# Four matrix layers on one core: product 4 begins each step, maxima over partitions come from TensorE, raw blocks leave by SP's queue, layer 3's diagonals are made one step ahead

## The chip, the cores and the metric

The kernel runs on one core of one Trainium2 chip. The metric is device time in microseconds (us). The kernel before was timed three times; one further execution was profiled, and every row below is from that one.

## The reference

Four graph layers follow each other over one adjacency matrix `adj` (4096 x 4096, entries 0 or 1, symmetric, diagonal 1) and features `x` (4096 x 256). Each layer normalizes, multiplies by a scaled adjacency and by weights, and adds the result to `x`.

```
deg = max(sum(adj != 0, -1), 1)
h = relu(layernorm(x)); x = x + leaky_relu(A0 @ concat(h[:2048] @ wr, h[2048:] @ wd) + b0)
h = relu(layernorm(x)); x = x + (A1 @ h) @ W1.T + b1
h = relu(layernorm(x)); x = x + tanh((A2 @ h) @ W2.T + b2)
h = relu(layernorm(x)); x = x + relu((A3 @ h + h) @ W3 + b3)
```

`A0`, `A1` and `A2` are `adj`, with or without one more identity, scaled by inverse roots of the degrees on both sides; `A3` is `(adj + I) / deg`.

## The kernel before

**Layer 0** reads `adj` once from HBM, 64 pieces of 1 MB. ScalarE turns each into 8-bit numbers, which stay in SBUF (`field`), with row sums for the degrees. TensorE multiplies each row block as it arrives into three of eight column chunks (`acc(0)` to `acc(2)` in banks 0 to 5) and, in bursts, into partial sums of the other five (`partial_bank`, bank 6). Bank 7 is `input_bank`. When the stream has ended, TensorE finishes chunks 3 to 7, with accumulators in banks 6/7 and 2/3 by turns, and between these matmuls turns each finished chunk back (`untranspose`, eight transposes of 128x128). For a chunk, ScalarE copies the accumulator (`copy_pooled`), GpSimd adds the stored partial sums (`add_partials`), and `untranspose` waits for both.

Behind that runs the row work of chunk pair `b`: VectorE scales (`scale`, a bank into `update`), ScalarE bends (`bend`), VectorE adds `x` and takes moments (`add_update`), GpSimd takes an inverse root (`rsqrt`), VectorE makes the scales (`norm_scales`), ScalarE normalizes (`normalize`). `t_upper`/`t_both` on VectorE and `t_high_upper`/`t_high_both` on ScalarE then write the operands of the next layer over the 8-bit matrix. Before chunks 0 and 1 of row pairs are overwritten (`b` = 0 and 2), four blocks of 1 MB each must be in HBM (`room_for_t`): two slabs and two raw blocks, stored by GpSimd's queue (`spill_raw`), which first needs the diagonals taken out (`remove_diagonal`).

**Layers 1 to 3** use a scheme with seven products of half size, 1 to 7, in four steps per layer. `ORDER` says in which order the products of a step run, `BANK_OF` which bank each fills; product 3 fills bank 2, and product 6, always last, adds to the same bank. A product is 32 matmuls of 512 columns. Inside product 6 stands the first half of the projection of the step (`project(layer, i, 0)`, 24 matmuls), and inside the first product of the next step, after 9 of its 16 places (18 matmuls), the second half. For that second half VectorE has to add the last sum from bank 2 (`last_sum`), empty the projection's bank (`scale`) and make the low part (`low`), in this order. At the start of a layer the first products are cut, and the projection stands behind 16 matmuls. In layer 3 each product ends with 8 matmuls of 128 columns on diagonals that VectorE makes (`make_diags`), in two buffers by turns.

Each engine runs its instructions in the order written, and waits on counters (`wait_ge`); SP and GpSimd issue nearly all DMAs the same way. Maxima over partitions are needed twice: of the first weights (`wmax`), early in layer 0, and of the later weights and the degrees (`maxes`) after the stream; from the second follow the scales of every later layer.

Of the kernel before, what the change touches and what calls it, by code (L numbers as in the profile page):

```python
# [39 lines left out]
ORDER = (3, 4, 7, 2, 1, 5, 6)  # L40
# [50 lines left out]
def build(nc, x_in, adj, wr, wd, b0, w1t, b1, w2t, b2, w3, b3, out):  # L91
    ctx = ExitStack()
    with ctx:
# [112 lines left out]
        deg_bits = sb("deg_bits", [P, T], I32)  # L206
# [9 lines left out]
        maxes = sb("maxes", [P, 4], F32)  # L216
# [5 lines left out]
        power = sb("power", [P, T], F32)  # L222
# [5 lines left out]
        newton_a = sb("newton_a", [P, T], F32)  # L228
        newton_b = sb("newton_b", [P, T], F32)
# [14 lines left out]
        partial_bank, input_bank = bank[6], bank[7]  # L244

# [21 lines left out]
        wmax_part_made = sem("wmax_part_made")  # L267
        wmax_made = sem("wmax_made")
        diag_added = sem("diag_added")
# [10 lines left out]
        maxes_part_made = sem("maxes_part_made")  # L280
        maxes_made = sem("maxes_made")
# [77 lines left out]
        def _(sp):  # L359
            sp.dma_start(x_pairs[:, 0], x_in_pairs[0]).then_inc(x_pair_in[0], 16)  # L360
            for k in range(2 * T):
# [8 lines left out]
                if k == 1:  # L370
                    sp.dma_start(x_pairs[:, 1], x_in_pairs[1]).then_inc(x_pair_in[1], 16)
# [48 lines left out]

            for i in range(NC):
                for s in range(2):
                    if i < NC - 1 or s == 0:
                        store_x(0, i, s)
                    if i < NC - 1:
                        load_x(0, i + 1, s)
            store_x(0, NC - 1, 1)
# [39 lines left out]
        def _(pool):  # L467
            pool.memset(ident[:, :], 0.0).then_inc(pool_step, 1)
            pool.memset(power[:, :], -0.5)
# [6 lines left out]
            pool.wait_ge(wmax_part_made, 1)  # L476
            pool.partition_all_reduce(wmax[:, 0:1], wmax_part[:, 0:1], P,
                                      bass.bass_isa.ReduceOp.max).then_inc(wmax_made, 1)
            pool.wait_ge(pool_step, 2)

            for j in range(T):
# [4 lines left out]
                if j == T - 1:  # L486
                    pool.wait_ge(deg_made, 1)
                    pool.tensor_tensor(dinv[:, :], deg[:, :], power[:, :], ALU.pow).then_inc(dinv_made, 1)  # L488
                    pool.wait_ge(maxes_part_made, 2)
                    pool.partition_all_reduce(maxes[:, :], maxes_part[:, :], P, bass.bass_isa.ReduceOp.max) \  # L490
                        .then_inc(maxes_made, 1)
# [34 lines left out]
            def spill_raw(c):  # L526

                pool.wait_ge(diag_removed, 2 * c + 2)
                spill(c, 3, quarter(c, 0, 0))
                spill(c, 4, quarter(c, 1, 1))  # L530
                for b, (side, half) in enumerate(((0, 1), (1, 0))):
                    pool.dma_start(raw_dram[c, b], quarter(c, side, half)).then_inc(raw_spilled[c], 16)

# [17 lines left out]
            load_partials(STREAMED)  # L551
            for ch in range(STREAMED):
                remove_diagonal(ch)
                if ch == 1:
                    spill_raw(0)
# [806 lines left out]
```

## Time and profile before

| | |
|---|---|
| time, median of 3 (range) | 1004.29 us (1003.66 to 1004.94) |
| profiled execution | 1002.93 us, span 1001.1 us |
| mean granted clock of TensorE | 0.985 |
| busy share of the span | TensorE 93%, VectorE 52%, ScalarE 32%, GpSimd 18% |

The span runs from the first to the last instruction of the profiled execution; its time holds 1.8 us more. In the rows, PE is TensorE, PEld its weight loads, DVE is VectorE, ACT is ScalarE, POOL is GpSimd, and SPq the DMA issues of SyncE. L791 is line 791 of the listing. In square brackets stands how long the engine sat idle before the instruction, and what ended that; "issue" is a wait that the profile can't put a name to.

### The profile page before, as it was taken

To read this page: it belongs to the slowest core of one execution; us is meant where nothing else is said; L and a number is where in the kernel's file an instruction comes from. 1 tells how busy PE (TensorE), PEld (TensorE's weight loads), DVE (VectorE), ACT (ScalarE), POOL (GpSimd) and SP (SyncE) were. 2 spreads that over 40 slices of the span, in tenths; PEclk is the share of its full clock that TensorE was granted. 3 is DMA by queue.
4 is the path that set the end of the run, shared out by engine and by line. 5 is a ranking of instruction groups with operands and counts; after the bars stand their busy time and mean duration, and the time that the engine had idled before them with its cause. 6 is when DMAs were issued, how large, how long until landed. Compare 5 with 4: busy or idle time off the path is not lost.

```text
span 1001.1 us, 12340 instructions
## 1 busy us (share of the span) xinstructions
PE 928.1 (93%) x4832; PEld 468.8 (47%) x4832; DVE 515.8 (52%) x1208; ACT 322.3 (32%) x439; POOL 175.7 (18%) x202
## 2 busy tenths in 40 slices
PE   1789999999688999999999999999999989999896
PEld 1445555544344444454545454544454554544544
DVE  5555555536786766667656345463727250321314
ACT  5677777632443313122123122131403110100001
POOL 1011101026334101010111022121311122121100
PEclk9989999999798999999999999999999999999999
DMA  9999999946764584644272366453631546354421
GB/s 362 357 363 388 379 372 359 335 151 218 299 221 172 166 348 160 254 150 186 68 271 103 132 250 228 147 193 144 222 137 64 212 172 226 127 178 159 138 73 43
DMA packets 64826, 213.40 MB, mean 213 GB/s; under 512 B 4352, under 2 KB 43008, under 8 KB 44288
## 3 DMA queue, kind: packets, MB, share of 16 engines
q1 hardware_dynamic: 54752, 170.14, 47.4%
q0 software_dynamic: 6208, 38.80, 9.7%
q10 hardware_dynamic: 3808, 3.67, 1.1%
q8 instruction: 38, 0.62, 0.2%
q14 instruction: 20, 0.16, 0.0%
HBM read 159.65 MB, written 52.95 MB: 212 GB/s over the span
## 4 chain that ended last, share of the span: by engine, by line
PE 77%; DMA 7%; DVE 7%; issue 4%; ACT 3%; POOL 2%; SPq 0%; DVEq 0%; POOLq 0%; ACTq 0%
PE bank L791 57%; PE bank L655 11%; PE bank L741 6%; DMA arena<-in_adj 5%; ACT field L863 2%; PE bank L801 1%; DMA raw_blocks<-field 1%; PE bank L648 1%; DVE arena L1164 1%; DVE arena L1243 1%; DMA field<-s_slabs 1%; PE bank L639 1%; POOL dinv L488 1%; DVE arena L1178 0%; DVE stats L1023 0%
## 5 line engine op out<-in xcount | busy, mean ns | idle before, releaser
L791 PE MATMUL bank<-field 128*128 128x512 fp8e4 x2688 | 590.1, 379 | 10.9 <-DVE arena L1243 7.8
L791 PEld LDWEIGHTS bank<-field 128*128 128x128 f16 x2688 | 261.2, 98 | 319.1 <-issue 14.8
L655 PE MATMUL bank<-field 128*128 128x512 fp8e4 x1024 | 234.5, 388 | 0.0
L655 PEld LDWEIGHTS bank<-field 128*128 128x128 f16 x1024 | 102.4, 100 | 118.4 <-issue 9.9
L1243 DVE TENSOR_TENSOR arena<-bank,arena 128x512 f32<-128x512 f32 x48 | 33.2, 691 | 206.2 <-PE bank L801 99.5
L863 ACT ACTIVATE field<-arena,tiny 128x2048 fp8e4<-128x2048 f32 x64 | 127.9, 1999 | 32.6 <-DMA arena<-in_adj 32.4
L956 ACT ACTIVATE arena<-arena,pooled_unit 128x512 f16<-128x512 f32 x48 | 33.3, 718 | 179.3 <-DVE arena L1243 114.9
L950 ACT COPY arena<-bank 128x512 f32<-128x512 f32 x36 | 20.5, 586 | 214.9 <-PE bank L801 133.2
L916 ACT ACTIVATE arena<-arena,ln_bias,ln_scale 128x256 f32<-128x256 f32 x96 | 49.8, 589 | 77.1 <-DVE ln_bias L1192 71.3
L1248 DVE SCALAR_TENSOR_TENSOR arena<-arena,pooled_unit 128x512 f16<-128x512 f32 x48 | 36.0, 770 | 66.4 <-ACT arena L956 66.4
L741 PE MATMUL bank<-slots,arena 128*128 128x256 f16 x576 | 67.0, 273 | 1.0 <-DVE arena L1248 1.0
L741 PEld LDWEIGHTS bank<-slots,arena 128*128 128x128 f16 x576 | 56.2, 98 | 12.7 <-DVE arena L1248 1.3
L1164 DVE SCALAR_TENSOR_TENSOR arena<-bank,out_scale,slots 128x256 f32<-128x256 f32 x124 | 51.3, 476 | 10.5 <-PE bank L741 10.5
L610 POOL TENSOR_TENSOR field<-field,slots 128x512 fp8e4<-128x512 fp8e4 x28 | 30.6, 1094 | 148.1 <-DMA field<-s_slabs 147.8
L549 POOL TENSOR_TENSOR root<-radicand,power 128x4 f32<-128x4 f32 x24 | 27.1, 1130 | 155.2 <-DVE radicand L1183 155.2
L604 POOL TENSOR_TENSOR field<-field,ident 128x512 fp8e4<-128x512 fp8e4 x24 | 30.4, 1267 | 104.2 <-DMA field<-s_slabs 104.2
L485 POOL TENSOR_TENSOR field<-field,ident 128x128 fp8e4<-128x128 fp8e4 x32 | 13.5, 423 | 169.1 <-ACT field L863 158.6
L1180 DVE TENSOR_TENSOR arena<-arena 128x1024 f32<-128x1024 f32 x24 | 29.4, 1223 | 11.7 <-ACT arena L905 7.9
L524 POOL DMA_DIRECT2D s_slabs<-field x28 | 15.5, 555 | 111.9 <-DVE field L1108 51.2
L1023 DVE BATCH_NORM_STATS2 stats<-arena 128x6 f32<-128x256 f32 x96 | 33.7, 414 | 0.8
L648 PE MATMUL bank<-slots 128*128 128x256 f16 x192 | 24.8, 281 | 9.2 <-DVE slots L1037 9.2
L1043 DVE TENSOR_TENSOR radicand<-rowsum 128x2 f32<-128x2 f32 x16 | 2.6, 161 | 57.8 <-ACT field L863 57.8
(109 smaller groups left out, 602.3 us busy)
## 6 DMA issues: line engine op xcount, KB each, us to landing
arena<-in_adj SPq DMA_DIRECT2D x64, 1024.0 KB, 7.0
field<-s_slabs SPq DMA_DIRECT2D x60, 1024.0 KB, 4.8
s_slabs<-field POOLq DMA_DIRECT2D x28, 1024.0 KB, 5.3
x_between_layers<-arena SPq DMA_DIRECT2D x24, 512.0 KB, 3.4
arena<-x_between_layers SPq DMA_DIRECT2D x24, 512.0 KB, 5.5
arena<-in_x SPq DMA_DIRECT2D x8, 512.0 KB, 4.3
raw_blocks<-field POOLq DMA_DIRECT2D x4, 1024.0 KB, 13.9
field<-raw_blocks SPq DMA_DIRECT2D x4, 1024.0 KB, 6.5
```

Of the source, the lines that this page charges most:

```text
L610: pool.tensor_tensor(at, at, odd_diag[:, i % 2, side], ALU.subtract, saturate=False) \
L648: last = nc.tensor.matmul(input_bank[:, b * C:(b + 1) * C], hT[:, h, k, b, :], w_in[:, i // (T // 4), w, k, :], start=(k == 0 and h + w == ...
L655: done = nc.tensor.matmul(bank_[:, :], g[:, j, s, c * P:(c + 1) * P], columns(ch, j), start=(first and s == 0), stop=(last and s == 1))
L741: done = nc.tensor.matmul(y, pooled_parts[:, p, k, q * P:(q + 1) * P], w_proj[:, 3 - layer, w, k, :], start=(k == 0 and p + w == 0), stop= ...
L791: done = nc.tensor.matmul(bank[BANK_OF[k]][:, :], t_at(layer, b)[:, T_PLACE[k], q, h, :], rhs[:, CHUNKS[layer - 1][b] * CT + q, :], start= ...
L863: nc.scalar.activation(dst, src, ACT.Identity, bias=tiny[:, 0:1], scale=-CODE if h == j // H else CODE, accum_out=rowsum[:, j, h:h + 1], s ...
L916: last = nc.scalar.activation((g_low if s else g_top)[:, q, :], x[:, s, q, :], ACT.Relu, bias=ln_bias[:, q:q + 1], scale=ln_scale[:, q:q + 1])
L956: nc.scalar.activation(pooled_parts[:, 0, k, :], src[:, :], ACT.Copy, scale=pooled_unit[:, 1:2]) \
L1023: last = V.bn_stats(stats[:, q, :], tiles[:, q, :])
L1164: last = V.scalar_tensor_tensor(update[:, q, :], y, out_scale[:, layer, t:t + 1], bias[:, layer, :], ALU.mult, ALU.add)
L1243: V.tensor_tensor(dst[:, :], ins[0], ins[1], op).then_inc(sum_made, 1)
L1248: V.scalar_tensor_tensor(pooled_parts[:, 1, k, :], src[:, :], pooled_unit[:, 1:2], pooled_parts[:, 0, k, :], ALU.mult, ALU.subtract).then_ ...
```

## The change

- `ORDER` begins with 4, then 3. Product 4 fills bank 3, so the bank wait of the first product of a step is now on ScalarE's copy of product 4 in the step before (`sum_copied`), not on `last_sum`. ScalarE copies 4 before 3.
- Both maxima over partitions are made by TensorE: it transposes the column of partial maxima into one row (or four), VectorE reduces the row, and a small matmul with `power` (all -0.5) spreads the result over the partitions; VectorE reads it from the bank. TensorE waits for VectorE's last read (`pooled_unit_made`) before it starts chunk 3, whose accumulators lie in the same banks.
- `spill_raw` moves from GpSimd to SP, with both calls ahead of or between the first stores and loads of `x`. GpSimd's `load_partials(3)` goes behind the first three `remove_diagonal`.
- ScalarE copies chunks 3 and 4 before `t_high_both`. SP loads the second pair of `x` one piece later.
- In layer 3 `make_diags(i + 1)` stands at the end of step `i`, no longer in step `i + 1`.

```
-ORDER = (3, 4, 7, 2, 1, 5, 6)
+ORDER = (4, 3, 7, 2, 1, 5, 6)
...
+        wmax_all = partial_bank[:, P:P + 1]
+        maxes_all = input_bank[:, P:P + 4]
...
-                if k == 1:
+                if k == 2:
                     sp.dma_start(x_pairs[:, 1], x_in_pairs[1]).then_inc(x_pair_in[1], 16)
...
+            def spill_raw(c):
+
+                sp.wait_ge(diag_removed, 2 * c + 2)
+                sp.dma_start(s_dram[3 - 1, c], quarter(c, 0, 0)).then_inc(spilled[3, c], 16)
+                sp.dma_start(s_dram[4 - 1, c], quarter(c, 1, 1)).then_inc(spilled[4, c], 16)
+                for b, (side, half) in enumerate(((0, 1), (1, 0))):
+                    sp.dma_start(raw_dram[c, b], quarter(c, side, half)).then_inc(raw_spilled[c], 16)
+
+            spill_raw(0)
             for i in range(NC):
                 for s in range(2):
                     if i < NC - 1 or s == 0:
                         store_x(0, i, s)
                     if i < NC - 1:
                         load_x(0, i + 1, s)
+                    if i == 0 and s == 0:
+                        spill_raw(1)
...
-                    pool.wait_ge(maxes_part_made, 2)
-                    pool.partition_all_reduce(maxes[:, :], maxes_part[:, :], P, bass.bass_isa.ReduceOp.max) \
-                        .then_inc(maxes_made, 1)
...
-            load_partials(STREAMED)
             for ch in range(STREAMED):
                 remove_diagonal(ch)
-                if ch == 1:
-                    spill_raw(0)
+            load_partials(STREAMED)
             rsqrt(0)
             add_partials(3)
             remove_diagonal(3)
-            spill_raw(1)
...
+                    if j == T - 2:
+                        pe.wait_ge(maxes_part_made, 2)
+                        nc.tensor.transpose(input_bank[0:4, 0:P], maxes_part[:, :], ident[:, :]).then_inc(maxes_turned, 1)
+            pe.wait_ge(maxes_diag_made, 1)
+            nc.tensor.matmul(maxes_all[:, :], power[0:4, :], maxes_diag[0:4, :], start=True, stop=True).then_inc(maxes_made, 1)
...
                 if ch == STREAMED:
                     pe.wait_ge(partial_copied, len(units))
+                    pe.wait_ge(pooled_unit_made, 2)
...
                 if k == 6:
-                    pe.wait_ge(sum_copied, 3 * g_ + 1)
+                    pe.wait_ge(sum_copied, 3 * g_ + 2)
...
                 elif k == 4:
-                    pe.wait_ge(sum_copied, 3 * (g_ - 1) + 2)
+                    pe.wait_ge(sum_copied, 3 * (g_ - 1) + 1)
...
                 bend(2 * b)
+                if b < 2:
+                    copy_pooled(3 + b)
                 if b > 0:
                     t_high_both(b - 1)
-                if b < 2:
-                    copy_pooled(3 + b)
                 bend(2 * b + 1)
...
+            dve.wait_ge(maxes_turned, 1)
+            after(V.tensor_reduce(maxes_row[0:4, :], input_bank[0:4, 0:P], AX.X, ALU.max))
+            V.tensor_scalar(maxes_diag[0:4, :], ident[0:4, 0:4], maxes_row[0:4, 0:1], None, ALU.mult).then_inc(maxes_diag_made, 1)
+            dve.wait_ge(maxes_made, 1)
+            V.tensor_scalar(w_unit[:, 0, :], maxes_all[:, 0:3], -2.0 * 2.0 ** -14, 1e-30, ALU.mult, ALU.max)
+            V.tensor_scalar(pooled_unit[:, 0:1], maxes_all[:, 3:4], -4.0, 2.0, ALU.mult, ALU.add).then_inc(pooled_unit_made, 1)
+            dve.wait_ge(pooled_unit_made, 1)
+            V.reciprocal(pooled_unit[:, 1:2], pooled_unit[:, 0:1]).then_inc(pooled_unit_made, 1)
...
-                    if layer == 3 and i > 0:
-                        make_diags(i)
...
                     low(g_, 0, 1, sum_12)
                     low(g_, 0, 0, sum_11)
+                    if layer == 3 and i < NC - 1:
+                        make_diags(i + 1)
                     low(g_, 1, 0, sum_21)
```

TensorE's instructions across the border of two steps of layer 1 (L791 and L805 are products, L741 and L755 the projection, `waits` the counters waited for) were, before:

```order
L791 MATMUL bank2<-field 128x512 x10
L791 MATMUL bank2<-field 128x512 [waits sum_made,block_in11]
L791 MATMUL bank2<-field 128x512 x17
L741 MATMUL bank4<-slots,arena 128x256 [waits y_read,pooled_lo]
L741 MATMUL bank4<-slots,arena 128x256 x11
```

They are now:

```order
L805 MATMUL bank2<-field 128x512 x10
L805 MATMUL bank3<-field 128x512 [waits sum_copied,block_in22]
L805 MATMUL bank3<-field 128x512 x17
L755 MATMUL bank4<-slots,arena 128x256 [waits y_read,pooled_lo]
L755 MATMUL bank4<-slots,arena 128x256 x11
```

The tail of product 6 is followed by another bank and another counter; the projection stands where it stood.

GpSimd's instructions after the stream (L488 is the power for `dinv`, L490 the maxima, L494 and L500 the partial sums out and in, L521 `remove_diagonal`, L524 and L532 the stores of `spill_raw`, L549 `rsqrt`) were, before:

```order
L488 TENSOR_TENSOR dinv<-deg,power 128x32 [waits deg_made]
L490 ISA
L490 ISA maxes<-maxes_part 128x4 [waits maxes_part_made]
L494 DMA partial_sums<-arena 128x512 [waits partial_copied]
L500 DMA arena<-partial_sums 128x512 [waits partial_stored0]
L500 DMA arena<-partial_sums 128x512 [waits partial_stored1]
L521 ISA
L521 TENSOR_TENSOR field<-field,ident 128x4x128 [waits streamed] x2
L524 DMA s_slabs<-field 128x8192 [waits diag_removed]
L524 DMA s_slabs<-field 128x8192
L532 DMA raw_blocks<-field 128x8192 x2
L521 TENSOR_TENSOR field<-field,ident 128x4x128 [waits streamed]
```

They are now:

```order
L505 TENSOR_TENSOR dinv<-deg,power 128x32 [waits deg_made]
L508 DMA partial_sums<-arena 128x512 [waits partial_copied]
L535 TENSOR_TENSOR field<-field,ident 128x4x128 [waits streamed] x3
L514 DMA arena<-partial_sums 128x512 [waits partial_stored0]
L514 DMA arena<-partial_sums 128x512 [waits partial_stored1]
L555 TENSOR_TENSOR root<-radicand,power 128x4 [waits var_made]
```

The maxima and the unnamed instructions around them (L490 ISA, L521 ISA) are gone, and so are the four stores; the three `remove_diagonal` stand in one piece.

## Rows read from the trace of the kernel before

**Rows 1.** The page: TensorE's busy time and that of the others

```profile
PE 928.1 (93%) x4832; PEld 468.8 (47%) x4832; DVE 515.8 (52%) x1208; ACT 322.3 (32%) x439; POOL 175.7 (18%) x202
```

**Rows 2.** Busy time by stretch: stretch, us, PE, PEld, DVE, ACT, POOL, clock, DMA, GB/s

```profile
760.00:1001.00 241.00, 225.31 (x1303) 117.53 (x1301) 72.95 (x128) 27.15 (x43) 38.99 (x36) 1.00 0.40 139
```

**Rows 3.** TensorE's waits by releaser: us in total, times, longest

```profile
PE bank L699 <- issue: 18.3, 4, 9.2
...
PE bank L791 <- DVE arena L1243: 7.8, 9, 0.9
PE bank L801 <- DVE arena L1263: 3.6, 2, 1.8
PE bank L791 <- issue: 2.8, 2, 1.9
PE bank L801 <- DVE slots L1263: 1.8, 1, 1.8
```

**Rows 4.** The timeline at a border of two steps in layer 1: start, us, what

```profile
425.34 4.05 PE L791 MATMUL bank<-field 128*128 128x512 fp8e4 x18 [0.87 <-DVE arena L1243]
426.69 0.74 DVE L1248 SCALAR_TENSOR_TENSOR arena<-arena,pooled_unit 128x512 f16<-128x512 f32 x1
```

**Rows 5.** The timeline at the start of layer 3

```profile
754.51 3.61 PE L791 MATMUL bank<-field 128*128 128x512 fp8e4 x16 [1.95 <-issue]
755.90 0.74 DVE L1248 SCALAR_TENSOR_TENSOR arena<-arena,pooled_unit 128x512 f16<-128x512 f32 x1
```

**Rows 6.** The timeline of VectorE late in a step of layer 3

```profile
809.63 1.47 DVE L1248 SCALAR_TENSOR_TENSOR arena<-arena,pooled_unit 128x512 f16<-128x512 f32 x1 [5.07 <-ACT arena L956]
```

**Rows 7.** The timeline around the second maxima, after the stream

```profile
223.58 2.06 ACT L896 COPY arena<-bank 128x512 f32<-128x512 f32 x4 [2.00 <-PE bank L655]
224.37 0.39 POOL L490 PARTITION_ALL_REDUCE maxes<-maxes_part  x1 [6.07 <-issue]
224.87 0.17 DVE L1138 TENSOR_SCALAR w_unit<-maxes 128x3 f32<-128x3 f32 x1 [6.19 <-POOL maxes L490]
225.12 0.16 DVE L1140 RECIPROCAL pooled_unit<-pooled_unit 128x1 f32<-128x1 f32 x1
235.57 2.14 POOL L521 TENSOR_TENSOR field<-field,ident 128x512 fp8e4<-128x512 fp8e4 x2 [7.60 <-issue]
```

**Rows 8.** The timeline of the end of layer 0

```profile
238.34 1.07 ACT L896 COPY arena<-bank 128x512 f32<-128x512 f32 x2 [6.07 <-PE bank L655]
245.03 1.06 PE L699 MATMUL bank<-ident,arena 128*128 128x128 f32 x8 [2.03 <-issue]
253.07 0.69 DVE L1204 SCALAR_TENSOR_TENSOR field<-arena 128x512 f32<-128x512 f32 x1 [4.71 <-DMA raw_blocks<-field]
257.55 1.23 DVE L1212 TENSOR_TENSOR field<-arena 128x1024 f32<-128x1024 f32 x1 [0.57 <-ACT arena L916]
263.73 1.22 DVE L1180 TENSOR_TENSOR arena<-arena 128x1024 f32<-128x1024 f32 x1
270.89 0.16 DVE L1191 TENSOR_TENSOR ln_scale<-root,g_scale 128x4 f32<-128x4 f32 x1 [2.01 <-POOL root L549]
271.17 1.23 DVE L1180 TENSOR_TENSOR arena<-arena 128x1024 f32<-128x1024 f32 x1
274.36 0.69 DVE L1204 SCALAR_TENSOR_TENSOR field<-arena 128x512 f32<-128x512 f32 x1
278.83 1.22 DVE L1212 TENSOR_TENSOR field<-arena 128x1024 f32<-128x1024 f32 x1 [0.57 <-ACT arena L916]
287.87 1.22 DVE L1180 TENSOR_TENSOR arena<-arena 128x1024 f32<-128x1024 f32 x1
301.68 1.94 PE L699 MATMUL bank<-ident,arena 128*128 128x128 f32 x8 [4.81 <-issue]
```

**Rows 9.** DMA issues by line: size of each, median us to landing

```profile
raw_blocks<-field POOLq DMA_DIRECT2D x4, 1024.0 KB, 13.9
```

**Rows 10.** The timeline of SP's queue at the end of layer 0

```profile
266.55 0.37 SPq L394 DMA_DIRECT2D arena<-in_x  x1
```

## What the change will do to the time

> **What bounds the kernel now.** I read the page first, for which engine is full; then the busy time by stretch, for where that engine is not; then its waits by releaser; then the timeline at the places where they fall. TensorE is busy 928 of 1001 us, the next engine 516 [rows 1]. So a microsecond is won only where TensorE waits, or where it is made to wait no longer by work on a chain behind it. After layer 0 it is almost full: from 760 us on it idles 15.7 of 241 us, of which the three borders and three diagonals below are 8.0, at a clock of 1.00 [rows 2]. The waits by releaser [rows 3] name what is left. Nine times it waits 0.87 us for L1243, the `last_sum` that empties bank 2 at the border of two steps. Two waits of L791 without a name, 2.8 us together, are the starts of layers 2 and 3. Three waits of 1.8 us are for the diagonals of layer 3. And four waits before transposes (L699), 18.3 us in all, lie at the end of layer 0, where the chain runs through row work on VectorE, ScalarE and GpSimd, and TensorE comes too early whatever it does.
>
> **Borders of steps.** Product 4 opens the step in bank 3, whose reader is ScalarE's copy of four products ago, so the 0.87 us go. What is late next is the projection behind 18 matmuls, which needs VectorE's sum, scaling and low part; their start is tied to the end of product 6 and does not move. TensorE is free at 424.47, 18 matmuls at 4.05 us (0.22 each) take it to 428.5, and the low part ends at 427.43 [rows 4]. The cover is 1.1 us; without it the stall would only move 4 us on. Nine borders give 7.8 us. At the start of layer 2 the same wait is 2.8 - 1.95 = 0.85 us, and goes. At the start of layer 3 VectorE makes the first diagonals ahead of the last sum, and the change leaves them there: TensorE would be free at 752.56, its 16 matmuls end at 756.1, but the low part ends only at 756.64 [rows 5]. Of 1.95 us some 0.65 come back; 1.3 are won.
>
> **Diagonals one step ahead.** The three waits of 1.8 us go, 5.4 us [rows 3]. The three operations that make them now stand before the low part that in step 0 comes after 5.07 us of idle time [rows 6]; a wait of 1.8 us says that they are shorter than that, so they cost nothing. If that idle time were gone, they would delay the projection inside product 6 by as much as they won.
>
> Together these are 7.8 + 0.85 + 1.3 + 5.4 = 15.4 us; none depends on the other parts.
>
> **The maxima.** The second all-reduce itself takes 0.39 us, but GpSimd stands still 6.07 us before it and 7.60 us before the next ordinary operation, with nothing in the profile that it waits for [rows 7]; an unnamed instruction stands at both places in its order, and is gone now. That is 13.7 us in which `remove_diagonal`, and behind it the stores of the raw blocks, are held up. The Trainium skill, GPSIMD Engine Reference, section 4.1, gives a reduction over partitions to GpSimd, which speaks against this part; section 2.1 of the same page says that the first call of freshly loaded code costs about 6 us without a visible instruction. The two idle times agree with the second. By the first alone the exchange would be 0.39 us against what TensorE pays next, a loss of 0.8, the raw blocks would leave no sooner, and the whole gain would be 14.6 us.
>
> On TensorE the new way adds a transpose and a small matmul (0.13 us each, an eighth of the 1.06 us at 245.03 [rows 8]) and a wait until VectorE has read the bank: from L1138 to the end of L1140 it takes 0.41, and each of four hand-overs some 0.11, as from L490's end to L1138 [rows 7]. That is 1.1 us; I take 1.2, between the 0.4 of the reads alone and the 2.0 for which TensorE waited at 245.03. TensorE does not wait elsewhere here, so its chunk 3 ends 1.2 us later.
>
> The first maxima are costed at nothing. They release the first weights sooner, but the stream's first matmuls need the degrees of the second pair of row blocks, whose pieces come at the old pace. A gain of up to the 6.07 us of the second call can't be excluded; a loss is, since the second pair of `x` still arrives ahead of the fourth piece, with whose row sums its step on VectorE ends.
>
> **The end of layer 0.** Here I replay the chain with the durations of its rows. The stream ends at 223.6 [rows 7]. Two diagonals at 2.14 us the pair put SP's four stores at 225.8. Before, the same four could be issued at 237.7 and released VectorE's L1204 (`t_upper(0)`) at 253.07, 15.4 us later [rows 7, 8]; so they land by 241.2. That is no longer the last wait: it is now the row work of chunk 1. Chunk 3 is copied at 238.34 + 1.2 = 239.5 for 1.07 us, the bend has as many elements (another 1.07), and `add_update(1)` begins at 241.6. From such an addition to L1204 it takes 3.2 us (271.17 to 274.36), so `t_upper(0)` starts at 244.8, 8.2 us sooner [rows 8].
>
> `t_both(0)` follows 4.5 us later as before, at 249.3. But its casts now stand behind the copy of chunk 4. TensorE, 1.2 us late, reaches the fourth transposes at 244.2 (I take it that GpSimd's additions for chunk 3, with no stores ahead of them now, end before), and 0.9 us and 30 matmuls of 0.22 later ends chunk 4, at 251.7; the copy takes it to 252.8. Of the 6.2 us of `t_both(0)` (257.55 to 263.73) 5.0 remain after its first addition: it ends at 257.8. The partial sums that GpSimd now adds at that moment may stretch it: the second `t_both`, beside which GpSimd does that, takes 9.0 us (278.83 to 287.87) instead of 6.2. I take half of the 2.8, so `add_update(2)` starts at 259.3, not 263.73. Its wait of 2.01 us for GpSimd's root (270.89) goes, since the partial sums ahead of the root are done 10 us sooner; `add_update(3)` comes 5.1 us of work and a bend of 1.1 later, at 265.6 instead of 271.17. From there on the rows repeat themselves: two halves of layer 0's last row work, each ended by ScalarE or VectorE, with TensorE waiting at 301.68 [rows 8]. So it continues **5.6 us** sooner into layer 1. Ends of this term: nothing, if `x` arrives late (below), and 8.2, the advance of `t_upper(0)`.
>
> **Sum.** 15.4 + 5.6 = 21.0 us. The profiled execution took 1002.93, so 981.9; the median of the runs is 1.4 us above it, so 983.3.
>
> **The rivals.** *SP's queue.* The second store and load of `x` now stand on SP behind four more megabytes, which wait for the diagonal of chunk 3. Before, the load was issued at 266.55 and `add_update(3)` began 4.6 us after it [rows 8, 10]. For it: raw blocks took 13.9 us to land [rows 9]. Against it: the first four megabytes are gone before the second four start, while before both lay in the queues together. If the load is issued no sooner than 266.55, the 5.6 us are lost: 988.9.
>
> *The row work is shorter than replayed.* Neither `t_both` is stretched, since GpSimd's additions fall elsewhere: 1.4 + 2.8 us more, 979.1. The 18.3 us of waits [rows 3] leave room for it; that both additions are released by the same copies speaks against it.
>
> *The border stall only moves.* If the cover of 1.1 us fails, because VectorE comes to the last sum later, the nine waits come back before the projection: 991.1. The rows at 424 show VectorE ready there.
>
> *Slower.* SP's stores go one after the other at the 13.9 us of the rows, from 225.8 to 281.4. Then `t_upper(0)` starts 28.3 us later than before, and the kernel takes 1004.3 + 28.3 - 15.4 = 1017. It decides from a landing at 268.5 on (253.07 + 15.4). The 15.4 us for four stores at once before speak against it.
>
> *Nothing.* The stalls of TensorE are given back elsewhere, for example because the weights' loads or the slabs' arrival bind at once: 1004. Against it speaks that TensorE is at a clock of 1.00 there and that its waits by releaser name no weights and no slab among the long ones [rows 2, 3].
>
> **How the numbers follow.** Chances: replay 0.63 (980 to 986), SP's queue 0.15 (989), shorter row work 0.10 (979), border stall moved 0.06 (991), slower 0.03, nothing 0.03. The predicted time is the replay's, 983.3. The range from 977 to 990 holds the first three, 0.88 of the chance, with the first maxima's possible gain in part. Within 0.2% (2 us), about what a measurement of this kernel can tell from no change, lies only the last case: faster 0.94, same 0.03, slower 0.03.
>
> **What would show it.** In the profile after, the waits of L791's successor for the last sum are gone, and no new wait stands before the projection except 0.6 us at the start of layer 3; the waits for diagonals are gone; GpSimd has no idle time without a name after the stream; `t_upper(0)` starts near 245 and waits for no DMA; the transposes that stood at 301.68 stand near 296; TensorE idles about 1 us before chunk 3, and now also before the transposes of chunk 5, where it comes too early, off the path. The prediction is wrong if the load of `x` is issued after 262, if the projection waits at each border, or if layer 1 starts less than 3 us sooner.

## The result, and the profile after

The changed kernel takes 981.3 us (median of four runs, 976.91 to 982.65), the kernel before on the same chip 1004.62. The ratio is 0.9761, with a 95% interval of 0.9729 to 0.9794: 24 us less, between 21 and 27. The profiled execution took 982.02 us, its span is 980.2. Products are now L805, the projection is L755, matmuls of chunks L658, `untranspose` L712.

The page after [rows 1], and a late stretch of layers 2 and 3 (columns as in [rows 2]):

```profile
PE 927.6 (95%) x4838; PEld 470.3 (48%) x4838; DVE 518.1 (53%) x1211; ACT 322.5 (33%) x439; POOL 174.4 (18%) x192
```

```profile
745.00:980.00 235.00, 226.78 (x1322) 119.57 (x1320) 77.78 (x136) 28.20 (x44) 39.32 (x36) 0.99 0.41 146
```

TensorE does the same work in 21 us less span; in these stretches, which begin close to the start of layer 3, it idles 8.2 of 235 us, where it idled 15.7 of 241. Its waits by releaser (us in total, times, longest) answer to [rows 3]:

```profile
PE bank L712 <- issue: 11.0, 3, 4.9
...
PE bank L755 <- DVE arena L1268: 1.7, 2, 1.0
PE bank L658 <- DVE pooled_unit L1157: 0.6, 1, 0.6
...
PE bank L805 <- POOL field L607: 0.2, 1, 0.2
```

No product waits for the last sum and no diagonal matmul (L815) for its diagonal. Of the two waits of L755, the 1.0 at the very end was there before; the other is new, at the start of layer 3. Next, the timeline at a border of two steps in layer 1 [rows 4], and at projections of layer 3 [rows 5]:

```profile
370.18 2.78 PE L755 MATMUL bank<-slots,arena 128*128 128x256 f16 x24
...
417.72 6.21 PE L805 MATMUL bank<-field 128*128 128x512 fp8e4 x28
...
422.26 0.74 DVE L1268 SCALAR_TENSOR_TENSOR arena<-arena,pooled_unit 128x512 f16<-128x512 f32 x1
...
423.76 2.78 PE L755 MATMUL bank<-slots,arena 128*128 128x256 f16 x24
...
746.09 2.79 PE L755 MATMUL bank<-slots,arena 128*128 128x256 f16 x24 [0.68 <-DVE arena L1268]
...
803.25 2.78 PE L755 MATMUL bank<-slots,arena 128*128 128x256 f16 x24
...
859.96 2.78 PE L755 MATMUL bank<-slots,arena 128*128 128x256 f16 x24
```

The low part ends at 423.0 and the projection starts at 423.76 without a wait. From second half to second half of the projection a step of layer 1 takes 53.58 us, one of layer 3 56.71. The same marks before:

```profile
374.61 2.78 PE L741 MATMUL bank<-slots,arena 128*128 128x256 f16 x24
...
429.23 2.78 PE L741 MATMUL bank<-slots,arena 128*128 128x256 f16 x24
...
816.14 2.78 PE L741 MATMUL bank<-slots,arena 128*128 128x256 f16 x24
...
875.86 2.78 PE L741 MATMUL bank<-slots,arena 128*128 128x256 f16 x24
```

These are 54.62 and 59.72. So a border gave 1.04, not the 0.87 of the wait's row, and a diagonal 59.72 - 56.71 - 1.04 = 1.97, not 1.80. The rows show where the 0.17 is. The 28 products at 417.72 have a row of 6.21 us, to 423.93, and yet the projection behind them starts at 423.76 with no wait: a row of matmuls ends 0.17 us later than the next starts. Idle time is counted from that end, so a wait's row is 0.17 us shorter than the time that the stall takes. The timeline around the second maxima [rows 7] is now:

```profile
225.56 0.38 PE L700 MATMUL bank<-maxes_diag,power 4*128 4x4 f32 x2
225.66 2.05 ACT L911 COPY arena<-bank 128x512 f32<-128x512 f32 x4 [2.11 <-PE bank L658]
225.72 3.22 POOL L535 TENSOR_TENSOR field<-field,ident 128x512 fp8e4<-128x512 fp8e4 x3 [1.28 <-PE bank L658]
226.54 2.32 PE L658 MATMUL bank<-field 128*128 128x512 fp8e4 x10 [0.61 <-DVE pooled_unit L1157]
...
228.70 1.04 PE L712 MATMUL bank<-ident,arena 128*128 128x128 f32 x8
```

GpSimd takes the diagonals out as soon as the stream's last matmul ends; its 13.7 us without a name are gone. In the kernel before, the first transposes behind the copy and the last transposes of layer 0 were:

```profile
225.54 1.04 PE L699 MATMUL bank<-ident,arena 128*128 128x128 f32 x8
...
321.27 1.07 PE L699 MATMUL bank<-ident,arena 128*128 128x128 f32 x8 [2.28 <-issue]
```

From the first copy to the first transposes of TensorE it is 3.04 us instead of 1.96, and the copy itself starts 0.11 later behind the matmul: the exchange costs TensorE 1.2 us. Last, the timeline of the end of layer 0 [rows 8, 10]:

```profile
228.77 2.26 SPq L436 DMA_DIRECT2D raw_blocks<-field  x2
...
243.56 2.25 DVE L1200 TENSOR_TENSOR arena<-arena 128x1024 f32<-128x1024 f32 x1 [3.02 <-ACT arena L918]
...
247.88 0.69 DVE L1224 SCALAR_TENSOR_TENSOR field<-arena 128x512 f32<-128x512 f32 x1
...
252.35 1.22 DVE L1232 TENSOR_TENSOR field<-arena 128x1024 f32<-128x1024 f32 x1 [0.57 <-ACT arena L931]
...
254.32 2.49 POOL L522 TENSOR_TENSOR arena<-arena 128x512 f32<-128x512 f32 x2 [4.86 <-ACT arena L911]
...
255.65 2.25 DVE L1236 TENSOR_TENSOR field<-field 128x1024 f16<-128x1024 f32 x1 [1.47 <-ACT field L946]
...
257.93 2.00 DVE L1239 TENSOR_TENSOR field<-arena 128x512 f32<-128x512 f32 x1
...
261.83 1.22 DVE L1200 TENSOR_TENSOR arena<-arena 128x1024 f32<-128x1024 f32 x1
262.15 0.38 SPq L403 DMA_DIRECT2D arena<-in_x  x1
...
267.79 1.22 DVE L1200 TENSOR_TENSOR arena<-arena 128x1024 f32<-128x1024 f32 x1 [0.86 <-ACT arena L918]
...
279.58 1.94 PE L712 MATMUL bank<-ident,arena 128*128 128x128 f32 x8 [4.91 <-issue]
...
298.29 1.94 PE L712 MATMUL bank<-ident,arena 128*128 128x128 f32 x8 [4.75 <-issue]
...
317.87 1.07 PE L712 MATMUL bank<-ident,arena 128*128 128x128 f32 x8 [1.30 <-issue]
```

`t_upper(0)` (L1224) waits for no DMA. In this execution the stream ended 2.08 us later than in the profiled one of before (225.66 against 223.58 for the first copy); counted from there, `t_upper(0)` starts 7.3 us sooner and the last transposes, at 317.87 where they stood at 321.27, 5.5 us sooner.

### The profile page after: what moved, and what is told of

The parts are those of the page before. It is cut to its first block, busy times and chain, and to the rows that moved or that the text cites. A ratio compares the mean times of both kernels' runs of the same rounds, so it can differ in the third digit from the quotient of the medians.

```text
span 980.2 us, 12347 instructions
## 1 busy us (share of the span) xinstructions
PE 927.6 (95%) x4838; PEld 470.3 (48%) x4838; DVE 518.1 (53%) x1211; ACT 322.5 (33%) x439; POOL 174.4 (18%) x192
## 4 chain that ended last, share of the span: by engine, by line
PE 83%; DMA 6%; DVE 6%; ACT 3%; issue 2%; POOL 0%; DVEq 0%; SPq 0%; ACTq 0%
PE bank L805 58%; PE bank L658 15%; PE bank L755 6%; DMA arena<-in_adj 6%; ACT field L878 2%; PE bank L815 1%; PE bank L651 1%; PE bank L712 1%; DVE arena L1184 1%; PE bank L642 1%; DMA field<-s_slabs 1%; DVE stats L1038 1%; DVE arena L1200 1%; DVE field L1236 0%; DVE field L1239 0%
## 5 line engine op out<-in xcount | busy, mean ns | idle before, releaser
L805 PE MATMUL bank<-field 128*128 128x512 fp8e4 x2688 | 588.9, 379 | 0.2 <-POOL field L607 0.2
L805 PEld LDWEIGHTS bank<-field 128*128 128x128 f16 x2688 | 261.8, 98 | 306.2 <-POOL field L607 1.0
L658 PE MATMUL bank<-field 128*128 128x512 fp8e4 x1024 | 234.9, 388 | 0.7 <-DVE pooled_unit L1157 0.6
L658 PEld LDWEIGHTS bank<-field 128*128 128x128 f16 x1024 | 102.2, 100 | 119.0 <-issue 10.3
L755 PE MATMUL bank<-slots,arena 128*128 128x256 f16 x576 | 67.0, 273 | 1.7 <-DVE arena L1268 1.7
L555 POOL TENSOR_TENSOR root<-radicand,power 128x4 f32<-128x4 f32 x24 | 33.6, 1400 | 171.8 <-DVE radicand L1203 171.8
L755 PEld LDWEIGHTS bank<-slots,arena 128*128 128x128 f16 x576 | 56.2, 98 | 13.6 <-DVE arena L1268 2.5
L607 POOL TENSOR_TENSOR field<-field,ident 128x512 fp8e4<-128x512 fp8e4 x24 | 28.1, 1174 | 103.8 <-DMA field<-s_slabs 103.8
L502 POOL TENSOR_TENSOR field<-field,ident 128x128 fp8e4<-128x128 fp8e4 x32 | 13.7, 428 | 182.8 <-ACT field L878 182.8
L1200 DVE TENSOR_TENSOR arena<-arena 128x1024 f32<-128x1024 f32 x24 | 30.4, 1265 | 15.6 <-ACT arena L920 7.9
L642 PE MATMUL bank<-ident,slots 128*128 128x128 f32 x64 | 11.4, 306 | 26.3 <-DVE field L1079 18.5
L538 POOL DMA_DIRECT2D s_slabs<-field x24 | 13.2, 549 | 99.9 <-DVE field L1125 55.9
```

The source lines that it names most:

```text
L555: pool.tensor_tensor(root[:, :], radicand[:, :], power[:, 0:CT], ALU.pow).then_inc(root_made, 1)
L658: done = nc.tensor.matmul(bank_[:, :], g[:, j, s, c * P:(c + 1) * P], columns(ch, j), start=(first and s == 0), stop=(last and s == 1))
L755: done = nc.tensor.matmul(y, pooled_parts[:, p, k, q * P:(q + 1) * P], w_proj[:, 3 - layer, w, k, :], start=(k == 0 and p + w == 0), stop= ...
L805: done = nc.tensor.matmul(bank[BANK_OF[k]][:, :], t_at(layer, b)[:, T_PLACE[k], q, h, :], rhs[:, CHUNKS[layer - 1][b] * CT + q, :], start= ...
L1200: V.tensor_tensor(xs, update[:, :, :], xs, ALU.add).then_inc(x_made, 1)
```

## The experiments

Because the end of the stream moves, every trace is cut at the same two marks: the first copy of the finished chunks (four in one row of ScalarE), and the last transposes of layer 0 before TensorE is full. The stretches are to the first mark, between the two, and from the second to the end of the span. "Dip" marks a trace in which the clock of TensorE fell behind the second mark (told with the first experiment). The last column is the median of the timed runs; the kernel before had 1005.04 beside the first four, 1003.62 beside the second four, 1004.59 beside the last four.

| kernel | stream | end of layer 0 | layers 1 to 3 | us |
|---|---|---|---|---|
| before | 223.58 | 97.69 | 679.83 | 1004.62 |
| changed | 225.66 | 92.21 | 662.33 | 981.3 |
| e1 steps only | 220.61 | 97.28 | 664.01 (dip) | 986.1 |
| e2 layer 0 only | 222.58 | 92.22 | 679.80 | 998.59 |
| e3 diagonals back | 223.35 | 92.22 | 670.03 (dip) | 988.27 |
| e4 pair one piece sooner | 224.89 | 92.22 | 662.39 | 981.95 |
| e5 second maxima by GpSimd | 224.18 | 100.71 | 662.41 | 989.97 |
| e6 raw blocks by GpSimd | 222.26 | 94.50 | 662.34 | 984.83 |
| e7 copies behind the casts | 225.88 | 91.74 | 662.48 | 980.83 |
| e8 first diagonals sooner | 226.85 | 92.25 | 661.40 | 980.68 |
| e9 first maxima by GpSimd | 226.44 | 93.53 | 664.13 (dip) | 982.54 |
| e10 e7 and e8 together | 224.81 | 91.30 | 661.69 | 979.63 |
| e11 changed, again | 223.59 | 92.25 | 662.36 | 981.36 |
| e12 e5, loads first | 224.15 | 101.58 | 664.17 (dip) | 991.22 |

**Only the order and the diagonals.** The kernel before with this, and with the counters, the place of the projection and the order of ScalarE's copies that belong to it:

```
-ORDER = (3, 4, 7, 2, 1, 5, 6)
+ORDER = (4, 3, 7, 2, 1, 5, 6)
...
-                    if layer == 3 and i > 0:
-                        make_diags(i)
...
+                    if layer == 3 and i < NC - 1:
+                        make_diags(i + 1)
```

> The kernel before with only the order of products (4 first) and the diagonals one step ahead; layer 0 as before. If the idle times of the rows are the whole price of a stall, it gains 15.4 us (about 989.2). If a stall also costs the refilling of TensorE's pipeline, as the distance between equal places of two steps says (54.62 us before, 53.59 after in layer 1; 59.72 and 56.71 in layer 3), it gains 9 x 1.03 + 3 x 1.98 + 0.98 + 1.43 = 17.6 us (about 987.0). If both parts lean on each other, it gains clearly less than either.

It took 986.1 us (983.66 to 987.44), ratio 0.9813 (0.9784 to 0.9843): 18.8 us less, which is nearer to the sum with refills. The layers lost 15.8 us of span, not 17.5, and the missing 1.7 have a place. In the four microseconds behind the last transposes of layer 0 the windows of e1 and of the changed kernel (columns as in [rows 2]) read:

```profile
318.00:322.00 4.00, 4.00 (x16) 1.95 (x17) 1.90 (x6) 1.69 (x4) 2.95 (x4) 0.62 0.30 121
```

```profile
318.00:322.00 4.00, 4.00 (x23) 2.24 (x23) 1.90 (x6) 1.71 (x4) 2.93 (x4) 1.00 0.31 125
```

The granted clock is 0.62 against 1.00, a mixture of 1.2 and 2.4 GHz, and 16 matmuls are done instead of 23. From the last transposes to the first projection of layer 1 it takes 45.33 us in e1, e3, e9 and e12, and 43.64 or 43.65 in the ten other traces, whose clock stays at 1.00 there: the dip costs 1.7 us. Without it e1's layers take 662.3, as those of the changed kernel. e3 runs the changed kernel's instructions up to layer 3 and has the dip too, so no edit here brings it about. Ahead of it TensorE had waited 2.60 us for the transposes in these four traces, and 1.30 to 2.28 in the ten (e1 first, then the windows of 10 us ahead of it, of e1 and of the changed kernel):

```profile
317.89 1.07 PE L699 MATMUL bank<-ident,arena 128*128 128x128 f32 x8 [2.60 <-issue]
```

```profile
300.00:310.00 10.00, 10.00 (x44) 4.31 (x43) 8.03 (x10) 3.83 (x6) 2.91 (x4) 0.90 0.52 191
```

```profile
300.00:310.00 10.00, 10.00 (x39) 4.16 (x37) 8.03 (x10) 3.84 (x6) 2.89 (x4) 0.78 0.51 192
```

The longer wait comes from the clock too: TensorE got 44 matmuls done at a mean of 0.90, and 39 at 0.78, while the transposes come 19.58 us behind those before them in both kernels; so it stood there sooner in e1. Where the lower clock falls ahead of the transposes, it costs nothing, since TensorE has to wait for them in any case.

**Only layer 0.** The changed kernel with the order and the diagonals of before (the diff above, reversed).

> The changed kernel with the order of products and the diagonals as before: all of the change in layer 0 alone. If the changed start of layer 0 is what ends the stream 2.1 us later in the changed kernel's trace, the gain is about 3.4 us (1001.2) and the stream's end lies near 225.7. If that is a difference between one execution and the next, the gain is about 5.5 us (999.1) on the mean of runs, and the stream's end lies anywhere between 223 and 226.

It took 998.59 us (996.45 to 1000.72), ratio 0.9933 (0.991 to 0.9955): 6.7 us less. The stretch between the marks is the changed kernel's to 0.01 us, the layers are those of before, and the stream ended 3.1 us sooner than in the changed kernel's trace though its code is the same there. So the two halves add up (18.8 + 6.7 = 25.5, against 24 with its interval of 21 to 27), and the 2.1 us are scatter.

**Diagonals back.** The changed kernel with `make_diags(i)` again at the place of before.

> The changed kernel with make_diags at its old place in layer 3. Three waits of TensorE for the diagonals come back: 5.4 us by the idle times, 5.9 us by the distance of steps, so about 987. If VectorE's later operations in the step were pushed onto the path by the move, less than 5 us.

988.27 us (987.41 to 990.25), ratio 0.9833 (0.9808 to 0.9859). The three waits of 1.80 are back. Of the 7.7 us more in the layers 1.7 are the dip; 6.0 remain, 2.0 for each wait (a step of layer 3 takes 58.68 us, in the changed kernel 56.71).

**Second pair of `x` one piece sooner**, as before the change:

```
-                if k == 2:
+                if k == 1:
                     sp.dma_start(x_pairs[:, 1], x_in_pairs[1]).then_inc(x_pair_in[1], 16)
```

> The changed kernel with the second pair of x loaded one piece earlier, as before. If that load is what ends the stream later, the stream ends near 223.7 and the time is about 979.3. If the place of the load does not matter, the time is within 1.5 us of the changed kernel's 981.3 and the stream's end scatters.

981.95 us (981.17 to 984.38); nothing moved.

**Second maxima by GpSimd again**, in the changed kernel:

```
+                    pool.wait_ge(maxes_part_made, 2)
+                    pool.partition_all_reduce(maxes_diag[:, :], maxes_part[:, :], P, bass.bass_isa.ReduceOp.max) \
+                        .then_inc(maxes_made, 1)
...
-            pe.wait_ge(maxes_diag_made, 1)
-            nc.tensor.matmul(maxes_all[:, :], power[0:4, :], maxes_diag[0:4, :], start=True, stop=True).then_inc(maxes_made, 1)
```

> The changed kernel with the second maxima made by GpSimd's all-reduce again (the first stay on TensorE); raw blocks still on SP's queue. If the standstills of GpSimd around the all-reduce are what held the raw blocks, t_upper(0) starts near 253 again and most of the 5.5 us is lost: about 986. If SP's queue alone is what matters, the time stays near 981.

989.97 us (989.1 to 992.17), ratio 0.9862 (0.9838 to 0.9886): 8.7 us more than the changed kernel, and the stretch between the marks is 8.5 longer. The timeline of e5, GpSimd first:

```profile
224.97 0.39 POOL L508 PARTITION_ALL_REDUCE maxes_diag<-maxes_part  x1 [5.62 <-issue]
...
233.05 4.18 POOL L539 TENSOR_TENSOR field<-field,ident 128x512 fp8e4<-128x512 fp8e4 x3 [7.06 <-issue]
...
248.25 2.48 POOL L526 TENSOR_TENSOR arena<-arena 128x512 f32<-128x512 f32 x2 [8.68 <-DMA arena<-partial_sums]
...
250.83 0.69 DVE L1219 SCALAR_TENSOR_TENSOR field<-arena 128x512 f32<-128x512 f32 x1 [6.55 <-DMA raw_blocks<-field]
...
250.83 1.94 PE L711 MATMUL bank<-ident,arena 128*128 128x128 f32 x8 [7.23 <-issue]
...
262.63 2.25 DVE L1231 TENSOR_TENSOR field<-field 128x1024 f16<-128x1024 f32 x1 [3.52 <-ACT field L944]
```

The standstill is back on both sides of the call (5.62 and 7.06), and its price is more than the whole gain of layer 0: the other edits there, left alone with it, make the stretch 3.0 us longer than before. The prediction's chain is one half of the price: `t_upper(0)` (L1219) waits 6.55 us for the raw blocks again and starts 26.65 us after the first mark, 4.4 later than in the changed kernel. The other half is GpSimd's partial sums. Their loads go out behind the diagonals and the raw blocks, the additions for chunk 3 wait 8.68 us for them and end at 250.7. Behind them GpSimd's next diagonal and root are late too, and `t_both(0)` begins another 2.0 later. TensorE waits 7.23 us for the same additions, chunk 4 comes late, and ScalarE's casts, which now stand behind the copy of chunk 4, keep VectorE waiting for 3.52 us, where it was 1.47. These three, 4.4, 2.0 and 2.1, are the 8.5. The maxima on TensorE with the rest of layer 0 as before were not run, so how much they are worth alone is not shown.

**GpSimd's loads first.** e5 with `load_partials(STREAMED)` ahead of the first three diagonals, as before the change.

> The experiment with the second maxima on GpSimd, and GpSimd's loads of chunk 3's partial sums ahead of the first three diagonals again, as in the kernel before. With the loads behind them the stretch from the copy of the first chunks to the last transposes was 100.7 us, 3.0 more than in the kernel before, and TensorE waited 7.2 us for chunk 3's partial sums. Theory: those 3 us come from the loads, which stand behind GpSimd's standstill; so the stretch is 97.7 or less and the time some 987 us. Rival: they come from another part (SP's queue, order of copies), and the stretch stays near 100.7, 990 us.

991.22 us (990.73 to 992.62), ratio 0.9869 (0.9856 to 0.9883), and 101.58 us between the marks: the theory falls. With the loads first, TensorE's wait of 7.23 us before the transposes of chunk 3 is gone, but no time is won by it. The raw blocks still hold `t_upper(0)` (6.79 us of waiting, 28.4 us after the first mark), and the timeline shows another loss behind it:

```profile
275.64 1.22 DVE L1195 TENSOR_TENSOR arena<-arena 128x1024 f32<-128x1024 f32 x1 [4.71 <-DMA arena<-in_x]
```

`add_update(3)` starts 51.5 us after the first mark, before it was 47.6 [rows 7, 8]; it waits 4.71 us for the load of `x` on SP's queue, which goes out 47.0 us after the mark, before it was 43.0. That is the prediction's first rival, which it had priced at 5.6.

**Raw blocks by GpSimd again.** The changed kernel with `spill_raw` on GpSimd, behind the second and the fourth diagonal:

```
-            spill_raw(0)
             for i in range(NC):
...
                 remove_diagonal(ch)
+                if ch == 1:
+                    spill_raw(0)
```

> The changed kernel with the raw blocks stored by GpSimd's queue again, at their old places; maxima on TensorE. If the standstills were the cause, the stores still leave at 228 and the time is within 2.5 us of 981.3 (GpSimd issues eight stores of 0.53 us, of which four lie ahead of a root that the path waits for). If SP's queue is the cause, it loses 5 us or more: about 987.

984.83 us (980.92 to 985.84), ratio 0.9811 (0.9784 to 0.9837), 2.3 us longer between the marks. `t_upper(0)` starts 21.95 us after the first mark, in the changed kernel 22.22: the blocks are in time from either queue. What comes late is GpSimd's second root, for the row work of chunk 1 (VectorE, e6):

```profile
249.35 0.16 DVE L1219 TENSOR_TENSOR ln_scale<-root,g_scale 128x4 f32<-128x4 f32 x1 [1.58 <-POOL root L560]
```

The second four stores stand right ahead of that root in GpSimd's queue; it starts at 248.28, where they end. So SP's queue is worth some 2 us, but by freeing GpSimd, not by storing sooner.

**Copies of chunks 3 and 4 behind the casts**, as before the change (`copy_pooled(3 + b)` after `t_high_both(b - 1)`).

> The changed kernel with ScalarE's copies of chunks 3 and 4 behind t_high_both, as before. By replay VectorE then ends t_both(0) near 258.7 instead of 261.8, but GpSimd's additions, and behind them the root for chunk 2, come 4 us later: the two nearly cancel, within 1.5 us of 981.3. If the copy ahead is what the layer's end lives by, it loses 3 us or more, and TensorE waits 3 us more for the transposes of chunk 4.

980.83 us (976.5 to 982.4), ratio 0.9761 (0.9729 to 0.9792); 0.5 us less between the marks. The timeline of VectorE in e7:

```profile
254.91 1.23 DVE L1236 TENSOR_TENSOR field<-field 128x1024 f16<-128x1024 f32 x1 [0.51 <-ACT field L946]
...
256.17 0.69 DVE L1239 TENSOR_TENSOR field<-arena 128x512 f32<-128x512 f32 x1
...
265.89 0.16 DVE L1211 TENSOR_TENSOR ln_scale<-root,g_scale 128x4 f32<-128x4 f32 x1 [1.98 <-POOL root L555]
...
267.51 1.23 DVE L1200 TENSOR_TENSOR arena<-arena 128x1024 f32<-128x1024 f32 x1 [1.26 <-DMA arena<-in_x]
```

With the copy late, GpSimd's additions fall behind `t_both(0)` instead of beside it; it takes 6.2 us, not 9.5. Then VectorE waits 1.98 for the root and 1.26 for `x`, and of the 3.3 us only 0.5 are left. This edit of the change is worth nothing.

**Layer 3's first diagonals inside layer 2's last step:**

```
-                    if layer == 3 and i == 0:
-                        make_diags(0)
...
+                    if layer == 2 and i == NC - 1:
+                        make_diags(0)
```

> The changed kernel with the first diagonals of layer 3 made inside the last step of layer 2, ahead of its last low part, where VectorE has 5 us idle, instead of ahead of the last sum. The wait before the projection at the start of layer 3 (0.7 us by the changed kernel's rows) goes, and nothing else moves: 0.7 to 1.0 us faster, about 980.4. If the idle time is not there, the projection inside product 6 comes later and nothing is won.

980.68 us (977.95 to 982.32), ratio 0.9763 (0.9737 to 0.979). In time this can't be told from the changed kernel; in its trace the projection at the start of layer 3 has no wait, and the layers take 661.40 instead of 662.33 to 662.48: 0.9 less.

```profile
746.39 2.78 PE L755 MATMUL bank<-slots,arena 128*128 128x256 f16 x24
```

**First maxima by GpSimd again**, the rest as changed.

> Only the first maxima (of the first weights) go back to GpSimd's reduction; all else is the changed kernel. Theory: this part is worth nothing, since the first weights, though ready 2.7 us later (in the traces before and after they end at 16.06 and 13.33), only start a first product whose successors wait for the degrees, and the first matmuls of the stream lie 0.4 us apart (25.69 and 25.33): the time stays within 1.5 us of the changed kernel's 981.3. Rival: the 6 us bound of the prediction holds in part, and the stream ends 2 us or more later: 983.3 or more. In the trace the first theory wants the first chunk's copy between 220.6 and 226.9, the spread of the profiled runs so far.

982.54 us (981.47 to 985.89), ratio 0.9786 (0.9769 to 0.9803); the stream's end is in the spread of the others. The stretch behind it is 1.3 us longer, and here too it is `x`:

```profile
265.54 0.38 SPq L403 DMA_DIRECT2D arena<-in_x  x1
...
269.88 1.22 DVE L1197 TENSOR_TENSOR arena<-arena 128x1024 f32<-128x1024 f32 x1 [2.16 <-DMA arena<-in_x]
```

The load is issued 39.1 us after the first mark, in the changed kernel 36.5. It waits for a store of `x` ahead of it to land; that store is issued 24.7 us after the mark in e9 and 24.8 in the changed kernel, and the load follows 14.4 us behind it in e9, 11.7 in the changed kernel. How an edit at 10 us would do that at 265 no row shows; that it is scatter of the DMAs is likely, not shown.

**The changed kernel again, and both small edits.**

> The changed kernel again, to see how far the end of the stream moves from run to run. If the 2.1 us by which its stream ended later than that of the kernel before are scatter, the copy of the first chunks starts anywhere from 220 to 227 us in its trace, while the stretch from there to the last transposes of layer 0 stays at 92.2 us and the rest at 662.3; the median lies within 1.5 us of 981.3. If they belong to the change, it starts near 225.7 again.

> The changed kernel with two edits of the earlier experiments together: layer 3's first diagonals made inside layer 2's last step (0.9 us less from layer 1's start to the end in its trace), and the copies of chunks 3 and 4 back behind the operands of the layer (0.5 us less from the stream's end to layer 1's start). If both hold, the trace has 91.7 us from the copy of the first chunks to the last transposes of layer 0 and 661.4 from there to the end, and the time is some 980.0 us, 1.3 less than the changed kernel; if either was scatter, 0.5 to 0.9 less, or nothing.

The changed kernel took 981.36 us (980.01 to 986.83), ratio 0.978 (0.9758 to 0.9802). Its stream ended at 223.59, and the two stretches are as in its first trace to 0.04 us. So the 2.1 us are scatter. With e7's and e8's edits it took 979.63 us (976.28 to 980.99), ratio 0.9742 (0.9723 to 0.9762). That is the lowest median here, 1.7 us below the changed kernel's beside it, of which the traces show 1.6 (92.25 - 91.30 and 662.36 - 661.69); the two intervals still overlap.

## Why the prediction was right

The prediction was 983.3 us (977 to 990); the median is 981.3. Its likeliest case, the replay, is what happened. Point by point:

- **Borders, diagonals, starts of layers.** The mechanism holds at each place: product 4 opens without a wait, the low part is done before the projection, and at the start of layer 3 0.68 us come back where 0.65 were said. The size was short. The sum was 15.4; layers 1 to 3 took 679.83 and now 662.33, 17.5 less, with both ends of the layers at the same marks. The step that was mis-sized is the price of a stall, taken as the wait in its row, which leaves out 0.17 us: nine borders at 1.04 are 9.4 (7.8 said), three diagonals at 1.97 5.9 (5.4), and the other 2.2 are the starts of layers 2 and 3 (2.15). e1 and e3 give the same once the dip is taken out (17.5, and 6.0 for the diagonals). That 2.1 us is the distance of the prediction from the result.
- **End of layer 0.** 5.6 were said, 5.5 measured (97.69 - 92.21). Counted in the frame of before, that is, less 2.08: `t_upper(0)` at 245.8 (244.8 said), `add_update(2)` at 259.75 (259.3), `add_update(3)` at 265.7 (265.6), the transposes of 301.68 at 296.2 (296). That the end came out so close is in part luck, since the steps within were off both ways. `t_upper(0)` came 1.0 late because `add_update(1)` too ran beside GpSimd's additions: L1200 at 243.56 took 2.25 us, and 1.22 at 261.83. `t_both(0)` took 9.5 us from its first addition, and 6.2 in e7, which has neither the copy ahead of the casts nor GpSimd's work beside it. Of these 3.3 us 1.0 is the wait for the casts (1.47 at L1236, 0.51 in e7), where the replay had 2.3, and 2.3 are the stretching, where the prediction took 1.4: L1236 took 2.25 beside GpSimd's additions (1.23 in e7), and L1239 2.00 beside the diagonal that follows them (0.69 in e7), which the prediction did not name. The Trainium skill, SBUF — State Buffer, "Who interferes with whom", says that a VectorE instruction with two inputs in SBUF and a GpSimd instruction that reads SBUF exclude each other; the rows agree.
- **The exchange on TensorE** cost the 1.2 us said, and it stands in the stretch already. GpSimd's standstill was 13.7 us of idle time; brought back alone (e5) it costs 8.5 of the path. The Trainium skill, GPSIMD Engine Reference, section 2.1, gives about 6 us to the first call of freshly loaded code; 5.62 in e5 agrees. The 7.06 behind the call, which that section does not name, come on top, so of the two idle times only the first speaks for it. By section 4.1 alone, GpSimd for reductions over partitions, layer 0 would have gained nothing and the time been 1004.3 - 14.6 = 989.7; the runs with TensorE's maxima speak against it.
- **First maxima at nothing.** The first weights are done sooner; the stream's first matmuls are not. In the changed kernel:

```profile
12.05 1.28 DVE L1095 SCALAR_TENSOR_TENSOR slots<-arena,wmax,slots 128x1024 f16<-128x1024 f32 x1
...
25.33 1.06 PE L658 MATMUL bank<-field 128*128 128x512 fp8e4 x2
```

  Before, the same two stood at 14.78 and 25.69. Of 2.7 us 0.4 are left at the first matmul, and e9 agrees.
- **The rivals.** SP's queue lost, but narrowly: the load went out at 262.15, 260.1 in the frame of before, where 262 was named as the limit. With an issue 2.6 us later from the first mark (e9) the addition started 1.3 later (43.4 instead of 42.1), so the margin was about 1.3 us; in e7 it was the binding wait, and in e12 it cost 4.71 us. The row work was not shorter than replayed, the border stall did not move on, and the stores did not go one after the other: no operation on VectorE waits for them.

Nearly three quarters of the 24 us (17.5) come from 14 stalls of 0.8 to 2 us on a full TensorE, and 5.5 from the end of layer 0, where the other edits win nothing without the second maxima on TensorE (e5). What stays open is whether the end of the stream moved: it lies between 220.6 and 226.9 in 14 traces, so a shift of a microsecond or two would not show. The timed difference leaves no need for one, being that of the two stretches behind it (5.5 + 17.5 = 23.0, against 23.3 between the medians).

## What to carry to other kernels

On a full engine a stall of under 1 us is worth its row and a little more, here 0.17 us, so measure a border from a mark in one step to the same mark in the next, and count such borders before larger idle times elsewhere. A small reduction on GpSimd must be priced with the standstill before the call and after it, and with what is queued behind it there. Where runs scatter more than an edit is worth, cut the traces at marks that don't depend on what scatters: six traces gave 92.21 to 92.25 us for a stretch whose kernels scattered by 3 to 7 us.

## What was not expected of the hardware

- A stall of TensorE takes 0.17 us more than the idle time in its row, at both kinds of place (0.87 and 1.04, 1.80 and 1.97): where no stall follows, the row of the matmuls ends 0.17 us after the next one has started (423.93 and 423.76).
- The lower clock cost nothing ahead of a wait and 1.7 us behind it. In four traces the granted clock was 0.64 to 0.67 over the 4 us from the start of the last transposes; in these four it had been higher over the 19.6 us ahead of them (a mean of 0.91, against 0.85 to 0.90 in the ten others) and TensorE had waited longest (2.60 us). What decides on which side it falls is not shown.
